# Projections in front of an attention block: banks for the values, place of the first normalising, and order of the first attention loads

## The edit

In the chunks that have no maxima (0 to 2) each tile of values has a bank of its own, and TensorE waits before a value tile only for the last chunk's values to be copied out. In chunk 0 the normalising and the low parts of the normalised tokens move on VectorE from between the keys to behind the first copy of values. In every chunk the next chunk's statistics move one value tile later (moments behind the second, the root behind the third). The first round's loads are no longer issued in one piece ahead of chunk 2's key stores and token load: the first halves of queries and keys go out behind chunk 2's token load and means, the second halves at that place in chunk 3, and the values in chunk 5.

```diff
--- before.py
+++ after.py
@@ -350,18 +350,6 @@
                     sp.wait_ge(spread_out, (c + 1) * 64)
                     sp.dma_start(mean_rstd[:], m.mean_rstd[c].unsqueeze(0).broadcast_to([P, TT, 2, P])).then_inc(spread_in, 16)
 
-                def first_round():
-                    sp.wait_ge(q_stored, 32 * 2)
-                    sp.wait_ge(k_stored, 32 * 2)
-                    sp.wait_ge(v_stored, 16 * 2)
-                    sp.wait_ge(w_lo_done, 2)
-                    sp.wait_ge(piece_lo, 2 * KD)
-                    fetch_q(sp, 0, 0, first_in)
-                    fetch_k(sp, 0, slice(0, CH), first_in)
-                    fetch_q(sp, 0, 1, rest_in)
-                    fetch_k(sp, 0, slice(CH, S), rest_in)
-                    fetch_v(sp, 0)
-
                 def store(it, half):
                     sp.wait_ge(divided, it * 2 + half + 1)
                     sp.dma_start(m.o.rearrange("g p (b s) -> b g p s", b=B)[it // NG, it % NG][:, half * CH:(half + 1) * CH],
@@ -400,7 +388,11 @@
                         sp.wait_ge(c_lo_done, c)
                         fetch_k(sp, 1, slice(0, S), loaded[1])
                     if c == 2:
-                        first_round()
+                        sp.wait_ge(q_stored, 32 * 2)
+                        sp.wait_ge(k_stored, 32 * 2)
+                        sp.wait_ge(v_stored, 16 * 2)
+                        sp.wait_ge(w_lo_done, 2)
+                        sp.wait_ge(piece_lo, 2 * KD)
                     if c == 5:
                         place_row(0)
                     sp.wait_ge(lo_done, c * GPC + 4)
@@ -410,6 +402,14 @@
                     if c + 1 < NCH:
                         sp.dma_start(x_t[:], xt[c + 1]).then_inc(x_t_loaded, 16)
                         moments_out(c + 1)
+                        if c == 2:
+                            fetch_q(sp, 0, 0, first_in)
+                            fetch_k(sp, 0, slice(0, CH), first_in)
+                        if c == 3:
+                            fetch_q(sp, 0, 1, rest_in)
+                            fetch_k(sp, 0, slice(CH, S), rest_in)
+                        if c == 5:
+                            fetch_v(sp, 0)
                     else:
                         fetch_q(sp, 1, 0, loaded[1])
                         fetch_q(sp, 1, 1, loaded[1])
@@ -607,31 +607,38 @@
                             dve.wait_ge(const_ready, 2)
                         maximum(OURS[c, at])
 
+                def inner_lo(c):
+                    for n, half in enumerate(HALVES):
+                        dve.wait_ge(t_hi_done, c * 2 + n + 1)
+                        dve.tensor_tensor(t_lo[:, half], x_t[:, half], t_hi[:, half].bitcast(F32),
+                                          ALU.subtract).then_inc(t_lo_done, 1)
+
                 def body(c, first, last, spots):
                     for g in range(NG):
-                        if g == 2:
+                        if g == 2 and not first:
                             normalise(c)
                         dve.wait_ge(hi_done, c * APC + g + 1)
                         dve.tensor_tensor(k_lo[:, g], bank[:, 4 + g], k_hi[:, g].bitcast(F32),
                                           ALU.subtract).then_inc(lo_done, 1)
                         if spots:
                             ours(c, g)
-                    for n, half in enumerate(HALVES):
-                        dve.wait_ge(t_hi_done, c * 2 + n + 1)
-                        dve.tensor_tensor(t_lo[:, half], x_t[:, half], t_hi[:, half].bitcast(F32),
-                                          ALU.subtract).then_inc(t_lo_done, 1)
                     if first:
                         dve.wait_ge(bv_in, 16)
+                    else:
+                        inner_lo(c)
                     for t in range(TT):
                         dve.wait_ge(filled, c * GPC + 4 + t + 1)
                         if not first and t == 0:
                             dve.wait_ge(v_stored, 16 * c)
-                        dve.tensor_tensor(v_out[:, t], bank[:, VB + t % 2], bv_row[:], ALU.add).then_inc(lo_done, 1)
+                        dve.tensor_tensor(v_out[:, t], bank[:, VB + (t % 2 if spots else t)], bv_row[:], ALU.add).then_inc(lo_done, 1)
                         if spots:
                             ours(c, NG + t)
-                        if not last and t == 0:
+                        if first and t == 0:
+                            normalise(c)
+                            inner_lo(c)
+                        if not last and t == 1:
                             moments(c + 1)
-                        if not last and t == 1:
+                        if not last and t == 2:
                             rstd(c + 1, False)
                     if not last:
                         dve.wait_ge(c_hi_done, c + 1)
@@ -889,11 +896,11 @@
                             if spots:
                                 ours(c, g)
                     for t in range(TT):
-                        if t >= 2:
+                        if spots and t >= 2:
                             pe.wait_ge(lo_done, c * GPC + 4 + t - 1)
                         elif not first:
-                            pe.wait_ge(lo_done, (c - 1) * GPC + 4 + t + 3)
-                        split_product(bank[:, VB + t % 2],
+                            pe.wait_ge(lo_done, (c - 1) * GPC + 4 + NG)
+                        split_product(bank[:, VB + (t % 2 if spots else t)],
                                       lambda k: [x[:, k, t * P:(t + 1) * P] for x in (c_hi, c_lo)],
                                       lambda k: [w_hi[:, 2, k], w_lo[2][:, k]], range(KD))
                         if spots:
```

## The program it belongs to

```python
x = x + xattn(layernorm(x), ctx, ctx, Wq, Wk, Wv, bv, Wo, bo)   # x, ctx: (4, 1024, 512) f32
x = x + ffn(layernorm(x), controller, f1, bias, f2)
# xattn: 16 heads of 32
qh, kh, vh = q @ Wq.T, k @ Wk.T, v @ Wv.T + bv
scores = where(mask, -inf, qh kh^T / sqrt(32));  out = softmax(scores) @ vh;  return out @ Wo.T + bo
# ffn: each of 32 experts x 4 sets takes the token with the largest logit of a group of 32 tokens,
#      relu(token @ f1 + bias) @ f2, and the result goes back to that token
```

## Where the time went without the edit

| | us |
|---|---|
| median of 3 runs | 1262.24 |
| lowest, highest | 1253.29, 1263.01 |
| profiled execution: time, span | 1258.98, 1257.3 |
| TensorE busy | 1147.6 (91%) |
| VectorE busy | 858.1 (68%) |
| ScalarE busy | 600.5 (48%) |
| GpSimd busy | 539.9 (43%) |
| projections' products on TensorE idle before it, for the copy of the values (L629) | 16.5 |

### Its profile

One profiled execution on the slowest core, in us unless ns is written; L12 is line 12 of the kernel. 1 busy time (PEld: TensorE's weight loads), 2 busy tenths in 40 slices (PEclk: granted clock), 3 DMA queues, 4 the chain that ended last, 5 costly groups with the idle time before them and its releaser, 6 DMA issues. The chain is left out here.

```text
span 1257.3 us, 28721 instructions
## 1 busy us (share of the span) xinstructions
PE 1147.6 (91%) x11328; PEld 791.5 (63%) x11328; DVE 858.1 (68%) x2197; ACT 600.5 (48%) x1110; POOL 539.9 (43%) x743
## 2 busy tenths in 40 slices
PE   5999899999999999999999999997489997788986
PEld 4788688887555555555555555552368887776654
DVE  6566677764777777777777777761367886665775
ACT  4122222223656566556556655554224444346874
POOL 1000000012776666777766666777345650000434
PEclk9899999999999999999999999999689998989999
DMA  8679967677555444555554444500698883863565
GB/s 298 227 269 290 333 244 272 242 210 240 126 135 118 105 107 104 118 126 135 135 133 100 104 106 107 127 18 17 194 322 263 266 273 118 295 237 81 164 175 170
DMA packets 169733, 223.42 MB, mean 178 GB/s; under 512 B 9728, under 2 KB 97280, under 8 KB 168576
## 3 DMA queue, kind: packets, MB, share of 16 engines
q1 hardware_dynamic: 169600, 221.61, 60.0%
HBM read 143.69 MB, written 77.63 MB: 176 GB/s over the span
## 5 line engine op out<-in xcount | busy, mean ns | idle before, releaser
L700 ACT ACTIVATE p_t<-p_bank 128x512 f32<-128x512 f32 (+1 forms) x608 | 304.3, 577 | 181.9 <-PE p_bank L802 180.2
L577 DVE CUSTOM_DVE_ANT_0 tried<-p_bank,ban 128x128 bf16<-128x128 f32 (+3 forms) x512 | 237.3, 486 | 68.4 <-PE p_bank L781 64.6
L781 PE MATMUL p_bank<-k_stack,q_stack 96*128 96x512 f32 (+3 forms) x768 | 277.4, 376 | 4.3 <-DVE mx_ab L580 2.2
L802 PE MATMUL p_bank<-q_stack,k_stack 97*128 97x512 f32 (+3 forms) x768 | 258.2, 356 | 9.6 <-ACT p_t L700 8.6
L580 DVE TENSOR_REDUCE mx_ab<-p_bank 128x1 f32<-128x512 f32 x256 | 176.0, 688 | 56.9 <-PE p_bank L781 55.3
L781 PEld LDWEIGHTS p_bank<-k_stack,q_stack 96*128 96x128 f32 x768 | 143.7, 189 | 101.7 <-issue 39.9
L802 PEld LDWEIGHTS p_bank<-q_stack,k_stack 97*128 97x128 f32 x768 | 144.5, 190 | 44.3 <-ACT p_t L700 29.3
L464 POOL TENSOR_SCALAR_AFFINE_SELECT p_t<-p_t 128x128 f32<-128x128 f32 (+2 forms) x288 | 103.0, 359 | 157.4 <-ACT p_t L700 150.9
L821 PE MATMUL p_bank<-p_t,v_tile 128*32 128x512 f32 (+3 forms) x1536 | 162.9, 492 | 0.0
L475 POOL TENSOR_TENSOR p_sum<-p_sum,p_t 128x512 f32<-128x512 f32 x128 | 160.1, 1284 | 0.0
L1380 POOL TENSOR_TENSOR o_sum<-o_sum,x_in 128x512 f32<-128x512 f32 x32 | 40.9, 1282 | 178.0 <-ACT o_sum L1408 177.2
(11 more groups left out here) (129 smaller groups left out, 2067.5 us busy)
## 6 DMA issues: line engine op xcount, KB each, us to landing
q_stack<-q_hi SPq DMA_DIRECT2D x64, 256.0 KB, 7.5
k_stack<-k_hi SPq DMA_DIRECT2D x30, 512.0 KB, 9.9
f_sb<-in_f SPq DMA_DIRECT2D x5, 2048.0 KB, 12.1
x_in<-in_x SPq DMA_DIRECT2D x8, 1024.0 KB, 9.3
x_t<-in_x_t SPq DMA_DIRECT2D x8, 1024.0 KB, 8.2
k_hi<-k_hi_s SPq DMA_DIRECT2D x8, 1024.0 KB, 4.9
k_lo<-k_lo_s SPq DMA_DIRECT2D x8, 1024.0 KB, 7.3
v_rows<-v_out SPq DMA_DIRECT2D x8, 1024.0 KB, 6.9
```

The lines of the kernel that those rows point to most:

```text
L577: dve.tensor_tensor_reduce(scrap, got, ban0[:] if i == 0 else ban[:, CH - w:CH], 1.0, -3e38, ALU.add, ALU.max, to[:, col:col + 1]).then_in ...
L700: act.activation(pt[:, k % SLOTS_P, u * m:(u + 1) * m, 0:w], bank[:, SB + n % SR, 0:m * w].rearrange("p (m w) -> p m w", m=m), ACT.Exp, sc ...
L781: pe.matmul(bank[:, to, 0:w], qs[it % SLOTS][0:R, i * P // CH, h, i * P % CH:i * P % CH + P], ks[it % SLOTS][0:R, h, t0:t0 + w], start=Tru ...
L802: mm = pe.matmul(bank[:, SB + n % SR, h % m * w:(h % m + 1) * w], ks[slot][0:R + 1, h, j * P:(j + 1) * P], qs[slot][0:R + 1, sh, h, CH - w ...
```

## Expected

The prediction took TensorE to bound the projections, so that only its gaps count. It summed 1262.2 - 9 (first chunk) - 7.3 (chunk 3) + 1 (late attention loads) = 1247 us, range 1239 to 1255.

## Measured

Faster: a run takes 1.5% less time than it did.

The changed kernel took 1240.21 us in the median (1239.66 to 1240.65) beside 1259.04 us for the kernel before on the same chip: a ratio of 0.985, 95% interval 0.981 to 0.990, which is 12.6 to 24.2 us less. A fourth run of the kernel before (1255.84) had brought its median from 1262.24 to 1259.04. The spans of the two profiled executions differ by 19.4 us (1257.3 and 1237.9).

What follows compares the result with a forecast made beforehand.

Steps and rivals of the forecast that it cites:

- the two main places: Gaps on TensorE in the first chunk (third value tile, 9.31 us) and in chunk 3 (2.28 and 3.45 us).
- small gaps that were put at nothing: TensorE in the projections: slices nearly full, gaps in only two places, the first chunk and chunk 3; no others counted.
- the queries' start at 32.9: First chunk: values run through to about 30.3 on four banks, so queries start at about 32.9 instead of 42.63.
- a gain of 9: First chunk: earlier queries, with a 2.6 us wait left and 0.7 us allowed for a lowered clock, gain 9 us.
- the 2.6 forecast: First chunk: a wait of 2.6 us is left on TensorE before the queries.
- the allowance: First chunk: 0.7 us allowed for a lowered clock after the 2.6 us wait that is left.
- the 25.9 forecast: First chunk, VectorE: normalising still begins near 25.9 and takes 4.7 us.
- 3.0 and 1.6 us on the lowered clock: After the first chunk's and chunk 3's gaps, clock 0.55 over 6.60 us and 0.69 over 5.20 us costs this extra.
- 7.3 us, because the means no longer come late: Chunk 3: loads no longer stand ahead of the means; gain 2.28 + 3.45 + 1.6 = 7.3 us.
- less 1 us for attention loads that do: Chunk 3: first six loads issued only some 10 us before the first maxima product wants them; 1 us taken off.
- they cost nothing: Later statistics: no cost seen, since the means have most of a chunk to arrive.
- The strongest way to a loss: First attention loads 15 to 20 us late, TensorE stands at chunk 3's first maxima, low clock: about 1264 us; slower 0.04.

## Review

### Why the prediction was right, and which of its terms were small

It forecast 1247 us, 15.3 us less than before; the changed kernel took 1240.21, 1.2 us above the low end of the range. Of the 6.8 us between, 3.2 come from the time before, taken as 1262.24 and measured again as 1259.04, and 3.5 from the gain, timed at 18.8 us. The interval of that gain, 12.6 to 24.2 us, takes in the forecast too; that the gain was larger is read from the two traces, whose spans differ by 19.4 us. The direction and the two main places were right; from the first values to the last queries the traces show 19.69 us, and of the 4.4 us that this is above the forecast, 1.05 lie in the first chunk, 0.39 in chunk 3, and 2.95 in small gaps that were put at nothing.

**The main cause.** TensorE, which bounds the projections, stood waiting for VectorE's copies of the values out of their two banks, 16.5 us in all, at length in two chunks: 9.31 us in the first, 2.28 and 3.45 us in chunk 3. None of these waits is left. Gaps and lowered clock together, the changed kernel takes away 10.05 us in the first chunk and 6.69 us in chunk 3, and 2.95 us in five others with small gaps: 19.69 us up to the last chunk's queries, nearly all of which reaches the end (19.4 us).

**The first chunk.** The prediction put the queries' start at 32.9 instead of 42.63 and took off 0.7 us for a lowered clock behind the gap that is left: a gain of 9. They started at 33.11, the gap was 1.81 us instead of the 2.6 forecast, and the granted clock stayed 1.00, so the allowance was not needed. From the first product of values to the next chunk's keys 10.05 us were gained (34.05 to 24.00); since the same stretch of the kernel before took 33.51 us in another run, about half a microsecond of that is the run's. The normalising began at 26.03, near the 25.9 forecast, right behind the first copy. Neither part of the change does this by itself. With the four banks alone the stretch became 7.28 us shorter: two of the keys' low parts still stood between the normalising and the low parts that the queries need, the queries waited 3.03 us, and the clock was 0.61 over the 4.4 us behind. With the changed order but two banks it became 5.21 us shorter: the fourth tile waited 4.46 us for the second copy, which stands behind the normalising. The Trainium skill says in "Perfetto Trace Analysis", section Optimizing Tensor Performance, that independent groups of products should rotate through different PSUM banks, so that copying out one overlaps the next. The trace agrees, with these 7.28 us. It also shows a limit: the 2.77 us that the banks alone did not gain were lost to waiting for the queries' low parts, and to the clock behind that wait.

**The clock.** The prediction put 3.0 and 1.6 us on the lowered clock behind the long gaps, beside their idle time, and that held. The products of the first chunk's third tile of values came 0.43 us apart behind the 9.31 us gap and come 0.23 us apart in the changed kernel:

```profile
35.10 0.63 PE L861 MATMUL p_bank<-wv_lo,c_hi 128*128 128x512 f32 x1
35.52 0.63 PE L862 MATMUL p_bank<-w_hi,c_lo 128*128 128x512 f32 x1
...
25.92 0.39 PE L868 MATMUL p_bank<-wv_lo,c_hi 128*128 128x512 f32 x1
26.15 0.39 PE L869 MATMUL p_bank<-w_hi,c_lo 128*128 128x512 f32 x1
```

"TensorE: Matmul & The Clock Gate" of the Trainium skill, Part 1, states two levels, 1.2 and 2.4 GHz; the factor of nearly two between these distances agrees.

**Chunk 3.** Forecast: 7.3 us, because the means no longer come late, less 1 us for attention loads that do; measured: 6.69 us, with a wait of 0.74 us for those loads. With the loads' new places alone chunk 3 gained 7.21 us and the kernel took 0.994 of its time before; with the banks alone chunk 3 gained nothing (42.85 us for 42.14). The cause is the place of the loads: behind thirteen of them the means' round trip through memory took 10.17 us from its first issue to its second, and 3.01 us without them. Why it is slow behind them, the order of the one queue or DMA engines that are full with the loads, no run separates.

**What was left out.** The prediction counted three gaps, 9.31, 2.28 and 3.45 us, which make 15.04 of the 16.5 us that the profile gave for this wait. The other five, in chunks 1, 2, 4, 5 and 6, it passed over, and of the later statistics it said that they cost nothing, not that they gain. These five were worth 1.19 + 1.76 = 2.95 us, twice what the idle column showed. The rows of TensorE in the kernel before show the five, and why, in chunk 2 (the second to fourth line):

```profile
72.99 0.50 PE L860 MATMUL p_bank<-w_hi,c_hi 128*128 128x512 f32 x1 [0.28 <-DVE v_out L629]
...
105.56 0.39 PE L862 MATMUL p_bank<-w_hi,c_lo 128*128 128x512 f32 x1
106.23 0.50 PE L860 MATMUL p_bank<-w_hi,c_hi 128*128 128x512 f32 x1 [0.28 <-DVE v_out L629]
106.56 0.39 PE L861 MATMUL p_bank<-wv_lo,c_hi 128*128 128x512 f32 x1
...
182.52 0.50 PE L860 MATMUL p_bank<-w_hi,c_hi 128*128 128x512 f32 x1 [0.24 <-DVE v_out L629]
...
218.06 0.50 PE L860 MATMUL p_bank<-w_hi,c_hi 128*128 128x512 f32 x1 [0.23 <-DVE v_out L629]
...
253.67 0.50 PE L860 MATMUL p_bank<-w_hi,c_hi 128*128 128x512 f32 x1 [0.45 <-DVE v_out L629]
```

Products overlap in these rows and start 0.23 us apart where there is no gap. Here the starts are 0.67 us apart, and the next 0.33: 0.54 us lost for 0.28 us shown. The statistics stood ahead of the copy that frees the bank: putting them back where they were brought the gaps of chunks 4 to 6 back, 1.83 us. In chunks 1 and 2 they did not come back, since four banks remove them too (with the banks alone the two chunks took 65.28 us instead of 66.47). The move also holds back the means and with them the first attention loads, which is the 0.74 us in chunk 3. So its net worth is 1.29 us in the two traces, too little to be seen in the time of the whole kernel (1239.23 us in one run with the statistics put back).

**The strongest way to a loss** that the prediction named, attention loads that land 15 to 20 us late and hold up chunk 3, came as a wait of 0.74 us.

### What to carry to other kernels

Where the bounding engine waits for a copy, add up all gaps with that releaser, the shortest too, and price each by the distance of the starts around it, not by the idle time shown. A buffer more and an earlier place in the order work on the same gap from two ends: see what the next stage then waits for before calling one of them enough. Where one program issues all transfers in order, a small transfer with a deadline (here the means) goes ahead of bulk loads that are wanted later, and a statistic that feeds it is moved back only as far as the loads behind it have slack.

### What was not expected of the hardware

The first attention loads move slowly with the DMA engines full. The busy time in the kernel before, while they are under way and behind them (the last two columns are the DMA share and GB/s):

```profile
102.00:115.00 13.00, 12.72 (x57) 10.19 (x56) 9.11 (x22) 2.98 (x4) 0.00 (x0) 1.00 1.07 221
...
115.00:125.00 10.00, 10.00 (x46) 8.31 (x45) 2.97 (x6) 2.09 (x4) 0.00 (x0) 1.00 1.00 355
```

In the changed kernel it is 236 GB/s at a share of 1.07 from 105 to 112 us, and 406 at 1.05 from 112 to 120. All of these loads but that of the values fill 32 partitions each, from 0, 32 or 64 on. "SBUF — State Buffer" of the Trainium skill, section on the DMA port swizzle, says that partitions 0 to 31 reach only 8 of 16 ports. The rates go that way, at 0.62 and 0.58 of those behind, but no run here changed the partitions, so the cause is not shown.

A gap of 2.28 us in the kernel before left the granted clock at 1.00 in the 3.1 us behind it. Behind gaps of 2.42 and 2.61 us, with the banks alone, it was 0.67 over 4.5 us and 0.66 over 5.0 us. So gaps of nearly the same length went with a full and with a lowered clock; what made the difference is not shown.
